# Attention probabilities of the widest steps turned by a DMA transpose instead of by TensorE

## The chip, the cores and the metric

The kernel runs on the 8 cores of one Trainium2 chip. Each core computes half of the token tiles of one of four sequences; no core talks to another. The metric is the device time in microseconds of the slowest core, the median of several executions.

## What is computed

The input `x` is [4, 1024, 512]. With `xn = layernorm(x)`:

```python
q, k, v = split(xn @ Wqkv + bqkv)            # 16 heads of 32
scores  = q @ k.T / sqrt(32) + alibi_causal  # slopes 2**(-h/2), -inf above the diagonal
s = softmax(scores) @ v @ Wo + bo
gate, up = split(xn @ w_gu.T)                # 1408 each; weights in fp4 with a scale per 128
y = (silu(gate) * up) @ w_down.T
out = x + s * silu(y / rms(y))
```

Nearly fp32 accuracy is wanted. The kernel gets it by splitting each operand of a large product into two f16 halves, hi = f16(a) and lo = f16(a - hi).

## The kernel before

**Tiles.** A core has 1024 keys and QT = 4 query tiles of 128 tokens. Attention goes in 64 steps: step s is head h = s // 4 and position n = s % 4. `TILE` is [0, 3, 1, 2], so that causal masking gives the four positions of a head widths of 256, 1024, 512 and 768 key columns (`WIDTH`). Position n = 1 is the one with 1024 columns.

**One step.** `scores` (L735) multiplies q with k into PSUM (`longs` for odd steps, `shorts` for even ones). VectorE's `masked_max` (L1061) adds the bias and the mask, writes `scores_sb` and takes the row maximum; ScalarE's `exponent` (L869) takes the exponential in place. To be multiplied with the values, the probabilities must stand with keys on the partitions, so `transposes` (L748) turns them in blocks of 128x128, in f32, on TensorE (L651), into one of two PSUM banks `pt`. A filling of a bank (up to 4 blocks) is a *unit*. ScalarE writes its hi half into `pt_sb` (`unit_to_hi`, L848), VectorE the lo half (`unit_to_lo`, L1014). Two steps later `times_values` (L753, matmuls of L764) multiplies both halves with `vals`. After a head's four positions `head_out` on VectorE (L1072) adds up and on GpSimd (L558) divides by the row sums and adds the bias.

**Filler.** The projections and the feed-forward part are cut into pieces of 4 or 3 matmuls of 512 columns (L659) and dealt over 66 steps (64 and 2 of tail) by `fill_plan`, so that each step gets about as many. The fp4 weights are decoded beside it: turned on TensorE (L680), split by ScalarE (L887, L890 or L848) and by VectorE or GpSimd.

**Order.** Every engine runs its list in order. The lists are written out by hand, one loop over the steps for each engine, and semaphores join them. On TensorE step s holds scores(s + 2), transposes(s - 1), times_values(s - 2), and the filler; for n = 0 the values come after the filler.

**SyncE's queue.** All DMAs are issued from SyncE, in order. `q4` and `k4` hold a head's q and k copied four times over the partitions (8 DMAs from SBUF to SBUF for each head, L490 and L497). The loads of head h wait until all scores of head h - 2 are there (`slot_full`, L483). `wo` (1 MB, L481) and the residual `xres` (1 MB, L503) are loaded near the end; GpSimd's `output_base` (L588) needs `xres` from step LAST - 3 = 63 on. In GpSimd's list the two first `output_base` stand ahead of the last head's `head_out`, whose result TensorE turns in `turn_output(KT - 1)` (L829) between the parts of the output projection.

```python
                late = (s - 2) % QT == 0
                if 2 <= s < STEPS + 2 and not late:
                    times_values(s - 2)
```

Of the kernel before, what the change touches and what calls it, by code (L numbers as in the profile page):

```python
# [17 lines left out]
ALU = mybir.AluOpType  # L18
# [7 lines left out]
P = 128  # L26
# [74 lines left out]
DN_LOAD = 12  # L101
SPLIT_FROM = 6
WO_AT = 53
TAIL_WEIGHTS = [1.0, 1.0]
WARM_UP = 11


def gated_attention_ffn(nc, x, wqkv, colb_t, bv, wo, bo, gu_packed, gu_scales, dn_packed, dn_scales,
# [15 lines left out]

    TILE = [i for n in range(QT // 2) for i in (n, QT - 1 - n)]
    WIDTH = [(2 * i + 2) * P for i in TILE]
    UNITS_OF = [-(-w // 512) for w in WIDTH]
    H_UNITS = sum(UNITS_OF)
    OUT_STEP = {58: 0, 60: 1, 62: 2}

    def prob_base(s):
# [95 lines left out]
    with ExitStack() as ctx:  # L227
# [27 lines left out]
        x_region = sb("x_region", [P, NT * D], F32)  # L255
        x_buf = x_region[:, :].rearrange("p (t d) -> p t d", t=NT)
        staged = x_region[:, 2048:3072].rearrange("p (c n) -> p c n", c=2)
        diag = [x_region[:, n * 1024:(n + 1) * 1024].bitcast(F16) for n in range(2)]
        gates = x_region[:, 0:QT * D].rearrange("p (t d) -> p t d", t=QT)
        wo_in = x_region[:, QT * D:QT * D + KT * D].rearrange("p (k d) -> p k d", k=KT)  # L260
        xres = x_region[:, QT * D:2 * QT * D].rearrange("p (t d) -> p t d", t=QT)
        xo = sb("xo", [P, QT, D], F32)
        scores_sb = sb("scores_sb", [P, sum(WIDTH)], F32)
        scores_of = [scores_sb[:, sum(WIDTH[:k]):sum(WIDTH[:k + 1])] for k in range(QT)]
# [1 line left out]
        q4 = sb("q4", [P, 2, TQ], F16)  # L266
        k4 = sb("k4", [P, 2, S], F16)
        pt_sb = sb("pt_sb", [P, 4, 2, 512], F16)
        dist = sb("dist", [P, S], F32)
        tf = sb("tf", [P, 2, 512], F32)  # L270
        th = sb("th", [P, 2, 512], F32)
        bv_sb = sb("bv_sb", [P, D], F32)

        code_region = sb("code_region", [P, GU_T * D // 8], U32)
# [75 lines left out]
        unit_hi = sem("unit_hi")  # L350
        unit_lo = sem("unit_lo")
        unit_used = sem("unit_used")
        o_read = sem("o_read")
        rsum_done = sem("rsum_done")
        rscale_done = sem("rscale_done")
# [82 lines left out]
        @block.sync  # L438
        def _(sp):
            def load_x(j):  # L440
                a, e = X_LOADS[j][0], X_LOADS[j][-1] + 1
                sp.dma_start(x_buf[:, a:e, :], x_t[:, a:e, :]).then_inc(x_in[j], 16)

            def load_w(piece):
                if piece == "v":
                    for k in range(KT):
                        sp.dma_start(wqkv_in[:, k, 2 * D:3 * D], wqkv[:, k, 2 * D:3 * D]).then_inc(wv_in[k], 16)
                else:
                    for c in (piece * P, D + piece * P):
                        sp.dma_start(wqkv_in[:, :, c:c + P], wqkv[:, :, c:c + P]).then_inc(w_in[piece], 16)  # L450

            load_x(0)
            load_x(1)
            sp.dma_start(ident[:, :], ident_t).then_inc(ident_in, 16)
            load_w("v")
            load_x(2)
            load_x(3)
            load_w(0)
            load_x(4)
            sp.dma_start(col[:, :], col_t).then_inc(small_in, 16)  # L460
            sp.dma_start(colb[:, :], colb_t).then_inc(small_in, 16)
            sp.dma_start(gu_in, gu_packed.bitcast(U32)).then_inc(gu_loaded, 16)
            sp.dma_start(scales_in[:, 0:GU_T * KT], gu_scales).then_inc(scales_loaded, 16)
            sp.dma_start(scales_in[:, GU_T * KT:], dn_scales).then_inc(scales_loaded, 16)
            sp.dma_start(dist[:, :], dist_t).then_inc(dist_in, 16)
            sp.dma_start(bv_sb[:, :], bv.partition_broadcast(P)).then_inc(bias_in, 16)
            for g in range(1, GROUPS):
                load_w(g)


            for h in range(HEADS):
                g, j = divmod(h, HPG)
                if h == DN_AT:
                    sp.wait_ge(codes, GU_BATCHES)
                    sp.dma_start(dn_in, dn_packed.bitcast(U32)).then_inc(dn_loaded, 16)
                    sp.dma_start(bo_sb, bo.partition_broadcast(P)).then_inc(bo_in, 16)
                if h == HEADS - 2:

                    sp.wait_ge(unit_full, unit["dec", DECS - 1] + 1)
                    sp.wait_ge(dec_lo, len(staged_no))  # L480
                    sp.dma_start(wo_in, wo).then_inc(wo_loaded, 16)  # L481
                if h >= 2:
                    sp.wait_ge(slot_full, QT * (h - 1))  # L483
                rows = slice(DH * j, DH * j + DH)
                places = [slice(DH * quarter, DH * quarter + DH) for quarter in range(4)]
                if j == 0:
                    sp.wait_ge(qk_hi, 3 * g + 2)
                    sp.wait_ge(qk_lo, 3 * g + 2)
                for quarter in range(4):
                    sp.dma_start(q4[places[quarter], h % 2, :], qk_nat[rows, g % 2, quarter // 2, 0:TQ]  # L490
                                 ).then_inc(q4_in[h % 2], 16)
                for quarter in (0, 2, 1, 3):
                    if j == 0 and quarter == 0:
                        sp.wait_ge(qk_hi, 3 * (g + 1))
                    if j == 0 and quarter == 1:
                        sp.wait_ge(qk_lo, 3 * (g + 1))
                    sp.dma_start(k4[places[quarter], h % 2, :], qk_nat[rows, g % 2, quarter % 2, TQ:TQ + S]  # L497
                                 ).then_inc(q4_in[h % 2], 16)

            sp.wait_ge(split_hi, SPLITS)  # L500
            sp.wait_ge(split_lo, SPLITS)
            x_own = x.rearrange("(n two p) d -> two p n d", two=2, p=P)[0]
            sp.dma_start(xres, x_own).then_inc(xres_in, 16)  # L503
            for n in range(QT):
                sp.wait_ge((res_even, res_odd)[n % 2], n // 2 + 1)
                sp.dma_start(out_t[:, n, :], xres[:, n, :]).then_inc(out_done, 16)
            sp.wait_ge(out_done, 16 * QT)

        @block.gpsimd
        def _(pool):  # L510
# [107 lines left out]
            for s in range(LAST + 1):  # L618
                for kind, i in ENDED[s]:
                    item(kind, i)  # L620
                if s in diag_at:
                    lay_scales(*diag_at[s])
                if s in dec_at:
                    dec_to_lo(dec_at[s])
                if s > QT and s % QT == 1 and s // QT <= HEADS:
                    head_out(s // QT - 1)
                if s == WO_AT:
                    pool.wait_ge(bo_in, 16)
                    nc.gpsimd.tensor_scalar(bo_sb, bo_sb, V_SCALE * W_SCALE, None, ALU.mult).then_inc(bias_done, 1)
                if s in (LAST - 3, LAST - 2):  # L630
                    output_base(s - (LAST - 3))
# [8 lines left out]
        def _(pe):  # L640
# [112 lines left out]
            def times_values(s):  # L753
                h, n = divmod(s, QT)
                i = TILE[n]
                if n == 0 and h >= 1:
                    pe.wait_ge(o_read, h)
                dst = ops[:, i * 2 * DH:(i + 1) * 2 * DH]
                for u, place, b0, blocks in units_of(s):
                    pe.wait_ge(unit_lo, split_no[u] + 1)  # L760
                    for b in range(blocks):
# [42 lines left out]
            for s in range(LAST):  # L804
# [2 lines left out]
                if 1 <= s <= STEPS:  # L807
                    transposes(s - 1)

                late = (s - 2) % QT == 0  # L810
                if 2 <= s < STEPS + 2 and not late:
                    times_values(s - 2)
                for n, now in enumerate(PLAN[s]):
                    piece(*now)
                    if n == 0 and prob_units(s - 1) < 2:
                        turn_beside(s)
                if s == 0:
                    scores(2)
                if 2 <= s < STEPS + 2 and late:
                    times_values(s - 2)  # L820
                if prob_units(s - 1) == 2:
                    turn_beside(s)

# [13 lines left out]
        def _(act):  # L837
# [31 lines left out]
            def exponent(s):  # L869
                h, n = divmod(s, QT)  # L870
                act.wait_ge(max_done, s + 1)
                if n == 0 and h >= 2:
                    act.wait_ge(rsum_done, h - 1)
                nc.scalar.activation(scores_of[n], scores_of[n], ACT.Exp, bias=mn[:, s % 4:s % 4 + 1], scale=-1.0,  # L874
                                     accum_out=sums[:, h % 2, TILE[n]:TILE[n] + 1]).then_inc(exp_done, 1)

            def dec_to_hi(d):

# [102 lines left out]
        def _(dve):  # L981
# [78 lines left out]

            def masked_max(s):  # L1061
                n = s % QT
                if s >= QT:
                    dve.wait_ge(unit_full, units_of(s - QT)[-1][0] + 1)
                if s >= 4:
                    dve.wait_ge(exp_done, s - 3)
# [2 lines left out]
                                               -SLOPES[s // QT] / QK_SCALE ** 2, 3e38, ALU.add, ALU.min,  # L1069
                                               mn[:, s % 4:s % 4 + 1]).then_inc(max_done, 1)  # L1070

            def head_out(h):  # L1072
                dve.wait_ge(unit_used, (h + 1) * H_UNITS)
                if h >= 1:
                    dve.wait_ge(o_norm, h)
                nc.vector.tensor_reduce(ored[:, :, :], ops[:, :].rearrange(
# [102 lines left out]
            for s in range(LAST + 1):  # L1179
                if s + 1 < STEPS:  # L1180
                    masked_max(s + 1)
                if 1 <= s <= STEPS:
                    for u, place, b0, blocks in units_of(s - 1):
                        w = blocks * P
                        unit_to_lo(u, pt_sb[:, place, 1, 0:w], pt_sb[:, place, 0, 0:w], w, 0, P_SCALE)
                for kind, i in ENDED[s]:
                    read(kind, i)
                if s > QT and s % QT == 1 and s // QT <= HEADS:
                    head_out(s // QT - 1)
                for part in SPLIT_AT.get(s - 1, []):  # L1190
                    w_to_lo(*part)
                if s in bits_at:
# [74 lines left out]
```

## Time and profile before

| | us |
|---|---|
| median of 3 runs | 262.74 (262.07 to 262.77) |
| the profiled execution | 263.36 |
| its span on core 3, the slowest | 261.6 |
| spans of the eight cores | 259.3 to 261.6 |
| TensorE busy | 243.7 (93%) |
| VectorE busy | 195.6 (75%) |
| ScalarE busy | 180.3 (69%) |
| GpSimd busy | 127.3 (49%) |

The prologue (layer norm, values, first q and k) takes about the first 47 us, the steps run from there to about 246 us, and the output projection is the rest. The profile is of core 3. A line such as L651 is the line that issued an instruction; L651 serves all fp32 transposes, and the names after it tell them apart. "Idle before" is the time in which an engine stood still just before the group's instructions, with what ended the wait. SPq is SyncE's own queue, where a row's duration is the time that issuing took, and not the transfer.

### The profile page before, as it was taken

The numbers are of one execution on the slowest core, as the hardware profiler recorded it, in microseconds if no ns is written. First come the engines' busy times: TensorE is split into PE (matmuls) and PEld (weight loads), VectorE is DVE, ScalarE is ACT, GpSimd is POOL, SyncE is SP. The second block draws the span as 40 slices with busy tenths as digits, with TensorE's granted clock in tenths as the row PEclk, the third lists the DMA queues.
The fourth block names the chain that finished last, engine by engine and source line by source line (L and its number), as shares of the span: only waits on it lengthen the run. The fifth ranks groups of instructions, "written<-read, shape, count | busy, mean of one in ns | idle before, by whom it ended". The sixth has DMA issues, their size and how long they took to land.

```text
span 261.6 us, 5547 instructions; the slowest of 8 cores (259.3 to 261.6 us)
## 1 busy us (share of the span) xinstructions
PE 243.7 (93%) x1931; PEld 144.0 (55%) x1931; DVE 195.6 (75%) x429; ACT 180.3 (69%) x378; POOL 127.3 (49%) x157
## 2 busy tenths in 40 slices
PE   6398989999897999999999999999999999999993
PEld 2134544456564655666675666665566656666541
DVE  4476976677798898877788978787879668777335
ACT  2414257668978888976887987968787679678320
POOL 1012978816677277543153955647140240305783
PEclk9869999999999999999999999999999999999999
DMA  6998401310202010232010120202033110400004
GB/s 165 297 298 182 109 3 30 91 42 21 51 11 60 4 50 16 61 98 60 12 50 23 40 60 5 60 3 63 2 97 139 49 44 17 158 5 4 3 0 160
DMA packets 14763, 17.28 MB, mean 66 GB/s; under 512 B 3088, under 2 KB 9360, under 8 KB 14608
## 3 DMA queue, kind: packets, MB, share of 16 engines
q1 hardware_dynamic: 14736, 16.93, 23.1%
q8 instruction: 16, 0.26, 0.4%
q14 instruction: 11, 0.09, 0.2%
HBM read 9.58 MB, written 1.05 MB: 41 GB/s over the span
## 4 chain that ended last, share of the span: by engine, by line
PE 69%; ACT 11%; DVE 7%; issue 6%; DMA 3%; POOL 2%; SPq 1%; ACTq 0%; DVEq 0%; POOLq 0%
PE work L659 39%; PE pt L651 11%; PE ops L764 5%; PE longs L744 3%; DMA h_region<-in_wqkv 3%; DVE pt_sb L1014 3%; ACT scores_sb L874 3%; PE pt L680 3%; ACT pt_sb L848 2%; PE work L697 2%; PE longs L778 2%; PE shorts L744 2%; ACT x_region L887 1%; PE work L778 1%; PE shorts L778 1%
## 5 line engine op out<-in xcount | busy, mean ns | idle before, releaser
L1014 DVE SCALAR_TENSOR_TENSOR pt_sb<-pt,pt_sb 128x512 f16<-128x512 f32 (+1 forms) x96 | 54.9, 598 | 28.4 <-ACT pt_sb L848 27.9
L659 PE MATMUL work<-xT,wgu_sb 128*128 128x512 f16 x264 | 64.5, 379 | 0.3 <-POOL wgu_sb L533 0.3
L874 ACT ACTIVATE scores_sb<-scores_sb,mn 128x256 f32<-128x256 f32 (+1 forms) x64 | 52.7, 824 | 2.5 <-DVE mn L1068 2.5
L848 ACT ACTIVATE pt_sb<-pt 128x512 f16<-128x512 f32 (+1 forms) x96 | 46.3, 515 | 10.4 <-PE pt L651 10.2
L651 PE MATMUL pt<-ident,scores_sb 128*128 128x128 f32 x320 | 46.3, 274 | 1.3 <-ACT x_region L887 0.6
L651 PEld LDWEIGHTS pt<-ident,scores_sb 128*128 128x128 f32 x320 | 37.1, 141 | 13.7 <-issue 4.9
L552 POOL TENSOR_TENSOR x_region<-ident,scales_in 128x512 f16<-128x512 f16 (+2 forms) x36 | 34.5, 969 | 19.3 <-DVE code_bits L1045 13.4
L659 PE MATMUL work<-xT,wqkv_sb 128*128 128x512 f16 x144 | 35.1, 379 | 0.6 <-issue 0.6
L659 PEld LDWEIGHTS work<-xT,wgu_sb 128*128 128x128 f16 x264 | 23.6, 98 | 21.7 <-issue 0.8
L1068 DVE CUSTOM_DVE_ANT_0 scores_sb<-longs,dist 128x1024 f32<-128x1024 f32 (+1 forms) x32 | 34.4, 1075 | 0.0
L659 PE MATMUL work<-wqkv_sb,h_region 128*128 128x512 f16 x132 | 31.4, 379 | 0.0
L764 PEld LDWEIGHTS ops<-vals,pt_sb 128*128 128x128 f16 x640 | 27.4, 98 | 4.5
L764 PE MATMUL ops<-vals,pt_sb 128*128 128x64 f16 x640 | 29.1, 193 | 0.0
L578 POOL TENSOR_TENSOR h_region<-th,h_region 128x512 f16<-128x512 f32 x11 | 12.8, 1163 | 33.0 <-ACT h_region L922 33.0
L659 PE MATMUL work<-wqkv_sb,xT 128*128 128x512 f16 x84 | 19.7, 385 | 1.1 <-DVE xT L1012 1.1
L659 PEld LDWEIGHTS work<-xT,wqkv_sb 128*128 128x128 f16 x144 | 13.0, 98 | 12.9 <-issue 0.8
L525 POOL TENSOR_TENSOR qk_nat<-tf,qk_nat 128x512 f16<-128x512 f32 x12 | 14.6, 1219 | 9.7 <-ACT qk_nat L867 7.6
L659 PEld LDWEIGHTS work<-wqkv_sb,h_region 128*128 128x128 f16 x132 | 12.0, 98 | 11.6
L1068 DVE CUSTOM_DVE_ANT_0 scores_sb<-shorts,dist 128x256 f32<-128x256 f32 (+1 forms) x32 | 17.5, 548 | 0.1
L744 PE MATMUL longs<-k,q 128*128 128x512 f16 x64 | 17.4, 353 | 0.0
L533 POOL TENSOR_TENSOR wgu_sb<-x_region,wgu_sb 128x512 f16<-128x512 f32 (+1 forms) x14 | 15.4, 1098 | 3.8 <-ACT wgu_sb L890 3.8
L680 PE MATMUL pt<-x_region,code_bits 128*128 128x128 f16 x132 | 13.0, 218 | 3.7 <-DVE wgu_sb L1014 2.3
(87 smaller groups left out, 343.7 us busy)
## 6 DMA issues: line engine op xcount, KB each, us to landing
k<-qk_nat SPq DMA_DIRECT2D x64, 64.0 KB, 2.0
h_region<-in_wqkv SPq DMA_DIRECT2D x12, 256.0 KB, 8.2
q<-qk_nat SPq DMA_DIRECT2D x64, 32.0 KB, 1.9
x_region<-in_x SPq DMA_DIRECT2D x3, 512.0 KB, 9.3
x_region<-in_wo SPq DMA_DIRECT2D x1, 1024.0 KB, 5.3
x_region<-in_x SPq DMA_DIRECT2D x1, 1024.0 KB, 5.2
out<-x_region SPq DMA_DIRECT2D x4, 256.0 KB, 2.2
code_region<-in_gu_packed SPq DMA_DIRECT2D x1, 704.0 KB, 9.1
```

What stands on the lines that cost most here:

```text
L525: nc.gpsimd.tensor_tensor(qk_nat[:, buf, 1, cols], tf[:, i % 2, :], qk_nat[:, buf, 0, cols], ALU.subtract).then_inc(qk_lo, 1)
L533: nc.gpsimd.tensor_tensor(lo, staged[:, n % 2, 0:dec_width(d)], hi, ALU.subtract).then_inc(dec_lo, 1)
L552: nc.gpsimd.tensor_tensor(diag[k % 2][:, q * n * P:(q + 1) * n * P].rearrange("p (b e) -> p b e", b=n), ident16[:, :].unsqueeze(1).broadca ...
L651: mm = nc.tensor.transpose(pt[u % 2][:, i * P:(i + 1) * P], source(i), ident[:, :])
L659: mm = nc.tensor.matmul(dst, *terms[i], start=(i == 0), stop=(i == n - 1))
L680: mm = nc.tensor.matmul(pt[u % 2][:, b * P:(b + 1) * P], codes_of, diag[k % 2][:, block * P:(block + 1) * P], start=True, stop=True)
L744: mm = nc.tensor.matmul(slots[s % 2][:, c:e], q4[:, h % 2, i * P:(i + 1) * P], k4[:, h % 2, c:e], start=True, stop=True)
L764: mm = nc.tensor.matmul(dst, pt_sb[:, place, c, b * P:(b + 1) * P], vals[:, t, h * 2 * DH:(h + 1) * 2 * DH], start=(t == 0 and c == 0), st ...
L848: nc.scalar.activation(dst, src, ACT.Copy, scale=scale).then_inc(unit_hi, 1)
L874: nc.scalar.activation(scores_of[n], scores_of[n], ACT.Exp, bias=mn[:, s % 4:s % 4 + 1], scale=-1.0, accum_out=sums[:, h % 2, TILE[n]:TILE ...
L1014: nc.vector.scalar_tensor_tensor(out=dst, in0=src, scalar=scale, in1=hi, op0=ALU.mult, op1=ALU.subtract).then_inc(unit_lo, 1)
L1068: nc.vector.tensor_tensor_reduce(scores_of[n], slots[s % 2][:, 0:WIDTH[n]], dist[:, S - WIDTH[n]:S], -SLOPES[s // QT] / QK_SCALE ** 2, 3e3 ...
```

## The change

For the positions listed in `DMA_TURNED = (1,)`, one step in four, the units are gone (`UNITS_OF` is 0). ScalarE writes the hi half of the whole row block, 128x1024, from `scores_sb` to `p_rows`; VectorE writes the lo half behind it; SyncE turns the 128x2048 f16 in one DMA transpose to `p_turned` (16 blocks of 128x128); and TensorE multiplies from there four steps after the scores' exponential instead of two (`DMA_LAG`). Each position has one `p_rows` and one `p_turned`, so ScalarE's next write waits for the DMA of the head before, and the next DMA for that head's value product.

```diff
+DMA_TURNED = (1,)
+LAG, DMA_LAG = 2, 4
...
-    UNITS_OF = [-(-w // 512) for w in WIDTH]
+    UNITS_OF = [0 if n in DMA_TURNED else -(-w // 512) for n, w in enumerate(WIDTH)]
...
+    LAG_OF = [DMA_LAG if n in DMA_TURNED else LAG for n in range(QT)]
+    HEAD_DONE = max(n + LAG_OF[n] for n in range(QT))
...
+        th = x_region[:, 3072:4096].rearrange("p (c n) -> p c n", c=2)
...
-        wo_in = x_region[:, QT * D:QT * D + KT * D].rearrange("p (k d) -> p k d", k=KT)
-        xres = x_region[:, QT * D:2 * QT * D].rearrange("p (t d) -> p t d", t=QT)
+        rings = wgu_sb[:, :, :, :, :].rearrange("p r c k n -> p r (c k n)").bitcast(F32)
+        wo_in = rings[:, 0, :].rearrange("p (k d) -> p k d", k=KT)
+        xres = rings[:, 1, :].rearrange("p (t d) -> p t d", t=QT)
...
-                if h == HEADS - 2:
-
-                    sp.wait_ge(unit_full, unit["dec", DECS - 1] + 1)
-                    sp.wait_ge(dec_lo, len(staged_no))
+                if h == HEADS - 1:
+
+                    sp.wait_ge(work_full, number["up", 7] + 1)
                     sp.dma_start(wo_in, wo).then_inc(wo_loaded, 16)
...
-            sp.wait_ge(split_hi, SPLITS)
-            sp.wait_ge(split_lo, SPLITS)
+            def turn_probabilities(s):
+
+                sp.wait_ge(p_lo, dma_turned(s) + 1)
+                if s >= QT:
+                    sp.wait_ge(p_used, dma_turned(s - QT) + 1)
+                sp.dma_start_transpose(p_turned[s % QT][:, :, :], p_rows[s % QT][:, :]).then_inc(p_in[s % QT], 16)
+
+            load_head(0)
+            load_head(1)
+            for s in range(STEPS):
+                if s % QT in DMA_TURNED:
+                    turn_probabilities(s)
+                if s % QT == 0 and s // QT + 2 < HEADS:
+                    load_head(s // QT + 2)
+
+            sp.wait_ge(work_full, number["up", 9] + 1)
             x_own = x.rearrange("(n two p) d -> two p n d", two=2, p=P)[0]
             sp.dma_start(xres, x_own).then_inc(xres_in, 16)
...
+                if n in DMA_TURNED:
+                    pe.wait_ge(p_in[n], 16 * (h + 1))
+                    blocks = WIDTH[n] // P
+                    for t in range(blocks):
+                        for c in range(2):
+                            mm = nc.tensor.matmul(dst, p_turned[n][:, c * blocks + t, :],
+                                                  vals[:, t, h * 2 * DH:(h + 1) * 2 * DH],
+                                                  start=(t == 0 and c == 0), stop=(t == blocks - 1 and c == 1))
+                    mm.then_inc(p_used, 1)
...
+                if n in DMA_TURNED:
+                    act.wait_ge(exp_done, s + 1)
+                    if s >= QT:
+                        act.wait_ge(p_in[n], 16 * h)
+                    nc.scalar.activation(p_rows[n][:, 0:WIDTH[n]], scores_of[n], ACT.Copy,
+                                         scale=P_SCALE).then_inc(p_hi, 1)
...
+            def rows_to_lo(s):
+                n, w = s % QT, WIDTH[s % QT]
+                dve.wait_ge(p_hi, dma_turned(s) + 1)
+                nc.vector.scalar_tensor_tensor(out=p_rows[n][:, w:2 * w], in0=scores_of[n], scalar=P_SCALE,
+                                               in1=p_rows[n][:, 0:w], op0=ALU.mult,
+                                               op1=ALU.subtract).then_inc(p_lo, 1)
...
             def head_out(h):
                 dve.wait_ge(unit_used, (h + 1) * H_UNITS)
+                dve.wait_ge(p_used, (h + 1) * len(DMA_TURNED))
...
+                    if (s - 1) % QT in DMA_TURNED:
+                        rows_to_lo(s - 1)
```

To make room in SBUF, the feed-forward's scratch `th` moves into `x_region`, and `wo_in` and `xres` into the rings of the decoded weights, which are free once the last products that read them have run. That changes what their loads wait for; `wo` now stands one head later in the queue, and `xres` behind the last transpose.

**The order on TensorE**, before, in a stretch without decoding, from the scores of position 2 on (`shorts` 512 are the scores of position 2, `longs` 512 and 256 those of position 3, `shorts` 256 and then `longs` 512 x2 the next head's positions 0 and 1; `pt<-ident,scores_sb` are transposes of probabilities, `ops` are values):

```order
L744 MATMUL shorts<-k,q 128x512
L651 MATMUL pt<-ident,scores_sb 128x128 x6
L764 MATMUL ops<-vals,pt_sb 128x64 x8
L659 MATMUL work<-xT,wgu_sb 128x512 x8
L744 MATMUL longs<-k,q 128x512
L744 MATMUL longs<-k,q 128x256
L651 MATMUL pt<-ident,scores_sb 128x128 x2
L764 MATMUL ops<-vals,pt_sb 128x64 x12
L659 MATMUL work<-xT,wgu_sb 128x512 x8
L744 MATMUL shorts<-k,q 128x256
L651 MATMUL pt<-ident,scores_sb 128x128 x8
L659 MATMUL work<-xT,wgu_sb 128x512 x8
```

and with the change, at the same place:

```order
L778 MATMUL shorts<-k,q 128x512
L685 MATMUL pt<-ident,scores_sb 128x128 x6
L807 MATMUL ops<-vals,pt_sb 128x64 x8
L693 MATMUL work<-xT,wgu_sb 128x512 x8
L778 MATMUL longs<-k,q 128x512
L778 MATMUL longs<-k,q 128x256
L685 MATMUL pt<-ident,scores_sb 128x128 x2
L798 MATMUL ops<-vals,p_turned 128x64 x16
L807 MATMUL ops<-vals,pt_sb 128x64 x12
L693 MATMUL work<-xT,wgu_sb 128x512 x8
L778 MATMUL shorts<-k,q 128x256
```

The 8 transposes behind the scores of width 256 are gone, and the 16 value matmuls of position 1 stand in the step that follows the next head's position 0, right behind its two transposes and ahead of the 12 of position 3.

**The order on SyncE at the end**, before:

```order
L481 DMA x_region<-in_wo 128x2048
L490 DMA q<-qk_nat 32x512 x4
L497 DMA k<-qk_nat 32x1024 x4
L490 DMA q<-qk_nat 32x512 x4
L497 DMA k<-qk_nat 32x1024 x4
L503 DMA x_region<-in_x 128x4x512
L506 DMA out<-x_region 128x512 x4
```

and with the change:

```order
L510 DMA q<-qk_nat 32x512 x4
L517 DMA k<-qk_nat 32x1024 x4
L525 DMA_TRANSPOSE p_turned<-p_rows 128x16x128
L501 DMA wgu_sb<-in_wo 128x2048
L510 DMA q<-qk_nat 32x512 x4
L517 DMA k<-qk_nat 32x1024 x4
L525 DMA_TRANSPOSE p_turned<-p_rows 128x16x128 x3
L537 DMA wgu_sb<-in_x 128x4x512
L540 DMA out<-wgu_sb 128x512 x4
```

In each head the transpose stands behind the eight loads for the head after next. The residual's load, which stood behind the last head's loads and a wait for the splits of `Wo`, is now behind the last three transposes, that of step 61 among them.

## Rows read from the trace of the kernel before

**Rows 1.** The page's first part: busy time of each engine
```profile
PE 243.7 (93%) x1931; PEld 144.0 (55%) x1931; DVE 195.6 (75%) x429; ACT 180.3 (69%) x378; POOL 127.3 (49%) x157
```

**Rows 2.** Windows of the main loop: busy us (x instructions) of each engine
```profile
60.00:105.00 45.00, 41.61 (x368) 25.30 (x364) 38.49 (x84) 38.97 (x83) 29.44 (x33) 1.00 0.11 29
105.00:240.00 135.00, 134.03 (x1206) 85.35 (x1206) 106.83 (x249) 106.66 (x234) 56.50 (x83) 1.00 0.18 51
```

**Rows 3.** Chain of waits, 60 to 240 us: start us, us, what
```profile
96.99 0.97 ACT pt_sb L848 x2
...
131.34 0.87 PE pt L651 x8
132.21 1.73 PE work L659 x8
```

**Rows 4.** Groups by line and form: busy us, mean ns | idle before, releaser
```profile
L651 PE MATMUL pt<-ident,scores_sb 128*128 128x128 f32 x320 | 46.3, 274 | 1.3 <-ACT x_region L887 0.6 <-DVE pt_sb L1014 0.2
L1014 DVE SCALAR_TENSOR_TENSOR pt_sb<-pt,pt_sb 128x512 f16<-128x512 f32 x64 | 42.8, 688 | 23.4 <-ACT pt_sb L848 23.2
...
L848 ACT ACTIVATE pt_sb<-pt 128x512 f16<-128x512 f32 x64 | 35.9, 585 | 8.7 <-PE pt L651 8.6
...
L874 ACT ACTIVATE scores_sb<-scores_sb,mn 128x1024 f32<-128x1024 f32 x16 | 18.3, 1144 | 1.1 <-DVE mn L1068 1.1
...
L1003 DVE SCALAR_TENSOR_TENSOR wqkv_sb<-h_region,wqkv_sb 128x512 f16<-128x512 f32 x12 | 9.3, 785 | 0.8 <-ACT wqkv_sb L841 0.8
...
L841 ACT ACTIVATE wqkv_sb<-h_region 128x512 f16<-128x512 f32 x12 | 7.4, 628 | 7.6 <-DMA h_region<-in_wqkv 7.6
```

**Rows 5.** Waits, 60 to 240 us: us in total, times, longest
```profile
DVE pt_sb L1014 <- ACT pt_sb L848: 24.9, 39, 1.9
```

**Rows 6.** Timeline of SyncE's queue: start us, us, what
```profile
116.62 2.37 SPq L490 DMA_DIRECT2D q<-qk_nat  x4
...
199.99 2.36 SPq L490 DMA_DIRECT2D q<-qk_nat  x4
202.39 2.43 SPq L497 DMA_DIRECT2D k<-qk_nat  x4
210.89 2.36 SPq L490 DMA_DIRECT2D q<-qk_nat  x4
...
224.49 0.38 SPq L503 DMA_DIRECT2D x_region<-in_x  x1
```

**Rows 7.** Timeline around one head's loads, other engines
```profile
199.00 1.15 ACT L874 ACTIVATE scores_sb<-scores_sb,mn 128x1024 f32<-128x1024 f32 x1 [0.37 <-DVE mn L1068]
...
200.01 0.51 PE L764 MATMUL ops<-vals,pt_sb 128*128 128x64 f16 x12
...
202.89 0.08 DVE L1068 DVE_READ_ACCUMULATOR2_ANT mn<- 128x1 f32 x1
```

**Rows 8.** DMA issues: KB each, median us from issue to landing
```profile
k<-qk_nat SPq DMA_DIRECT2D x64, 64.0 KB, 2.0
...
q<-qk_nat SPq DMA_DIRECT2D x64, 32.0 KB, 1.9
...
x_region<-in_x SPq DMA_DIRECT2D x1, 1024.0 KB, 5.2
...
code_region<-in_dn_packed SPq DMA_DIRECT2D x1, 352.0 KB, 3.3
```

**Rows 9.** Timeline of the end, 236 to 262 us
```profile
237.27 0.08 DVE L1068 DVE_READ_ACCUMULATOR2_ANT mn<- 128x1 f32 x1
...
239.99 1.27 POOL L594 TENSOR_TENSOR tf<-x_region,code_region 128x512 f32<-128x512 f32 x1
...
246.33 0.45 POOL L570 TENSOR_TENSOR xo<-xo,bv_sb 128x128 f32<-128x128 f32 x1
...
248.62 0.60 PE L651 MATMUL pt<-ident,xo 128*128 128x128 f32 x4
...
254.57 1.27 POOL L637 TENSOR_TENSOR x_region<-xo,x_region 128x512 f32<-128x512 f32 x1
```

## What the change should do, said before it ran

> **What bounds the kernel now.** I read the page first. TensorE is busy 93% of the span, VectorE 75% and ScalarE 69% [rows 1], so TensorE looks like the bound. The main loop cut into windows says it more exactly. From 105 to 240 us TensorE is busy 134.0 of 135 us, while VectorE and ScalarE have 106.8 and 106.7, that is 79%. From 60 to 105 us it is busy 41.6 of 45, with VectorE and ScalarE at 38.5 and 39.0, or 86% [rows 2]. There the chain of waits leaves TensorE for ScalarE's and VectorE's queues, as in the first row of [rows 3]. Later in the loop it runs for long stretches through TensorE alone, with the eight transposes of a 1024-wide step taking 0.87 us of it (the second row), next to eight filler matmuls at 1.73 (the third). So three quarters of the loop would follow a shorter TensorE list, and one quarter only partly.
>
> **TensorE's list.** 16 heads lose 8 of the f32 transposes each, 128 of the 320 in the first of [rows 4]. A mean there is 274 ns, but neighbours overlap; the chain's row gives what a group of eight takes from the list, 0.87 us. 16 x 0.87 = **13.9 us** go, none of it hidden. The 16 value matmuls of the step stay and move two steps later.
>
> **ScalarE and VectorE.** ScalarE drops 32 hi writes of 512 columns from PSUM, 0.585 us each or 18.7 in all, and gains 16 copies of 1024 columns from SBUF. The nearest rows are the exponential of 1024 columns, 1.144, and twice a copy of 512 from SBUF, 2 x 0.628. I take 1.1, so 17.6: no change. VectorE drops 32 lo writes of 0.688 (22.0) and gains 16 of 1024 columns with both operands in SBUF; the nearest row for such an operation is L1003 at 0.785 for 512 columns, so at most 1.57, and I take 1.4, 22.4 in all: no change either. All of these durations are in [rows 4]. In favour of the change, VectorE today stands idle 24.9 us for ScalarE's hi half [rows 5]; for a 1024-wide step that half will be written a step earlier.
>
> **What is given back.** The two engines keep their work in a shorter loop. Their share in the last 135 us rises from 79% to 106.8 / 125 = 85%, and in the first 45 to 94%. At 86% TensorE idled 3.4 of 45 us [rows 2]. If the later part came to idle at that rate, it would lose 9.4 us against 1.0 today, 8.4 more, and if the early part gained nothing, 3.5 more: 12 us at worst, 0 at best. The early stretch has more than a high share against it (the decoding and the q and k splits stand beside it), and the new order loosens the PSUM chain. I take **5 us**: half of the early 3.5, the rest later.
>
> **The transpose and SyncE's queue.** This decides the sign. A head's eight loads keep SyncE's queue issuing for 204.82 - 199.99 = 4.8 us [rows 6]. The transpose stands behind them. Its input would be ready earlier: the exponential starts at 199.00 and ends at 200.15, ScalarE's copy ends near 201.3, VectorE is free at 202.97 [rows 7] and takes 1.4, so 204.4, 4.4 us after the loads began. So the transpose is issued 4.8 us after them. TensorE wants the result when the next head's loads begin: at 200.01 it runs the 12 value matmuls of position 3 [rows 7], at 199.99 the loads start [rows 6], and the 16 of position 1 now stand right ahead of those 12. Eight heads took 210.89 - 116.62 = 94.3 us [rows 6], 11.8 each; less 0.87 and with 0.3 given back, 11.2. That leaves 11.2 - 4.8 = **6.4 us** from the issue of the transpose to its landing.
>
> The trace has no DMA transpose. Its 512 KB lie between a plain load of 352 KB, 3.3 us, and one of 1 MB, 5.2 [rows 8], so 3.8 as a plain transfer: the lower end. The upper end takes the 16 blocks of 128x128 (32 KB each) as if each were issued like a k load, 2.43 / 4 = 0.61 us [rows 6], with the last landing after 1.9 [rows 8]: 11.6. I take 5.5, nearer to the plain one because it is one instruction, with 3 of it as SyncE's issue (between a plain 0.6 and the 9.7 of sixteen). By this the wait on TensorE is covered with 0.9 us to spare: cost 0. That cover is thin. Where the landing takes T over 6.4, TensorE stalls; since a stall also moves the next loads back, each head loses (T - 6.4) / 2. A second chain takes over for long T, because `p_rows` and `p_turned` are single: landing, ScalarE's next copy 1.1, VectorE's lo 1.4, some 0.7 in their queues, next transpose. The head then takes T + 3.2.
>
> The Trainium skill (DMA: Bandwidth & Descriptors, Latency and other measured facts) gives a measured 261 GB/s for DMA transposes with a non-contiguous middle dimension. By that, an estimate, 512 KB move in 2.0 us and the wait would cost 0 as well.
>
> **The loads that moved.** `wo` is issued behind the transpose of step 49, about 3 us after 204.8, and lands by 213; ScalarE first reads it in step 53, a little after: 0. The residual is different. It was issued at 224.49 [rows 6] and GpSimd used it from 239.99 [rows 9]. Now it stands behind the transpose of step 61. In the old times, VectorE is done with the scores ahead of `rows_to_lo` at 237.35 [rows 9], so the halves are there at 238.8; with 3 us of issue and 5.2 of load [rows 8] the residual lands at 247.0. Then GpSimd does two output bases (four operations of 1.27, with gaps 5.1), and the last head's three small ones (1.25): 253.4. Today these end at 246.33 + 0.45 = 246.8, and TensorE turns them at 248.62 on schedule [rows 9]. TensorE would stand 253.4 - 248.6 = **4.8 us**, and all behind it moves. With an issue of 0.6 this is 2.4.
>
> **Sum.** The profiled execution took 263.4 us (span 261.6), 0.6 above the median of 262.7. 263.4 - 13.9 + 5 + 0 + 4.8 = 259.3; less the 0.6, **258.7 us**.
>
> **Rivals.**
> - *The landing is just too slow* (slower). T between 6.4 and about 10. At T = 8.5 each of 15 heads loses 1.05, or 15.8, and the end about 1.5 more: 276. It decides from the T at which the net gain of 4.0 is eaten, 6.4 + 2 x 4.0 / 15 = 6.9 us. For it: the margin is 0.9 us, on a T that no row shows. Against: 64 KB from SBUF to SBUF land in 2.0 [rows 8].
> - *The blocks go one after another* (much slower). At T = 11.6 a head takes 14.8, 3.6 over: 54 us, and with a queue busy for 9.7 instead of 3 the end loses some 6 more. 258.7 + 60 = 319. For it: nothing here shows that one instruction moves 16 blocks at the pace of a plain copy. A rule speaks for this side: the Trainium skill (VectorE: DVE Perf Modes, The three transpose paths) puts a 128x128 block at 1309 ns by DMA against 390 ns on TensorE. By an estimate from it, 16 in a row are 20.9 us, a head 24.1, and the kernel near 452.
> - *The engines behind eat the gain*: all 12 us are given back, 265.7. For it the 94% in the early stretch, against it the idle time of [rows 5].
> - *The residual is in time*, because the issue is short or GpSimd is less late than I think: 254.
>
> A change that does not do what it says can be left out: the order shows the transposes gone.
>
> **How the numbers follow.** My forecast's case has 0.44 (its own range 253 to 262), the residual in time 0.06, the slow landing 0.22, the blocks in series 0.20, the engines behind 0.08. The measurement can tell about 0.3% from no change, 0.8 us. Faster is the first but for a little, and the second: 0.48. Same is 0.06, from the first and the last. Slower is 0.46. The range goes from 252 to 290, which takes in T up to about 10, and leaves most of the series case out.
>
> **What would show it.** TensorE's transposes of probabilities at 192 instead of 320. The transpose's row: issue near 3 us, landing near 5.5. If right, the value matmuls from `p_turned` don't wait on the DMA, except perhaps in the last head; the loads of q and k come every 11.2 us; and between 236 and 250 GpSimd waits for the residual, then TensorE for `turn_output`. If TensorE waits in each head for `p_turned`, a landing over 6.4 us makes the prediction wrong. If it waits on ScalarE and VectorE instead, the give-back was mis-sized. If the end does not stretch, the residual's term is wrong.

## The result and the profile after

The changed kernel takes 1.0634 times the time of the one before, with a 95% interval of 1.0613 to 1.0655: 16.7 us more, some 279.4. Three of its six executions took 286 to 290 us, with the cores of one die at a lower granted clock, and like all such executions they are left out of the numbers. The forecast was 258.7, faster by 4. The profiled execution took 278.96, with a span of 277.2 on core 4.

Busy time of each engine, from the page, which answers to [rows 1]:

```profile
PE 236.5 (85%) x1803; PEld 130.2 (47%) x1803; DVE 202.0 (73%) x413; ACT 181.5 (65%) x362; POOL 139.9 (50%) x157
```

TensorE's busy time fell by 7 us, and from 93% to 85% of a longer span. The main loop in the windows of [rows 2]:

```profile
60.00:105.00 45.00, 37.65 (x334) 22.09 (x335) 40.11 (x79) 37.12 (x76) 32.00 (x33) 1.00 0.36 74
105.00:240.00 135.00, 122.84 (x1057) 71.30 (x1055) 106.99 (x227) 102.83 (x212) 63.25 (x78) 1.00 0.40 86
```

In neither is any engine busy more than 91% of the time: TensorE 37.7 of 45 and 122.8 of 135, VectorE 40.1 and 107.0, ScalarE 37.1 and 102.8. TensorE idles 19.5 us in these 180, against 4.4 before. The groups that answer to [rows 4], with those of the new lines:

```profile
L685 PE MATMUL pt<-ident,scores_sb 128*128 128x128 f32 x192 | 30.0, 276 | 5.1 <-ACT scores_sb L919 3.0 <-DVE pt_sb L1065 1.9
L1128 DVE SCALAR_TENSOR_TENSOR p_rows<-scores_sb,p_rows 128x1024 f16<-128x1024 f32 x16 | 24.4, 1528 | 0.0
...
L925 ACT ACTIVATE p_rows<-scores_sb 128x1024 f16<-128x1024 f32 x16 | 16.9, 1058 | 2.4 <-DMA p_turned<-p_rows 2.0
...
L1065 DVE SCALAR_TENSOR_TENSOR pt_sb<-pt,pt_sb 128x512 f16<-128x512 f32 x32 | 22.0, 687 | 10.5 <-ACT pt_sb L893 10.3
...
L1065 DVE SCALAR_TENSOR_TENSOR pt_sb<-pt,pt_sb 128x256 f16<-128x256 f32 x32 | 13.4, 418 | 20.4 <-ACT pt_sb L893 20.4
...
L798 PE MATMUL ops<-vals,p_turned 128*128 128x64 f16 x256 | 10.1, 193 | 1.1 <-DMA p_turned<-p_rows 1.1
```

The work is as forecast: 192 transposes in place of 320, the copy at 1.058 us (1.1 forecast), the lo half at 1.528 (1.4). What is new is the idle time in the last row of VectorE's, 20.4 us ahead of the halves of 256 columns. There are 32 of them, one for each 256-wide step and one for the second unit of each 768-wide step, and all of this idle time lies ahead of those of the 256-wide steps. The same group of the kernel before:

```profile
L1014 DVE SCALAR_TENSOR_TENSOR pt_sb<-pt,pt_sb 128x256 f16<-128x256 f32 x32 | 13.4, 419 | 5.0 <-ACT pt_sb L848 4.7
```

VectorE's idle time ahead of the halves of 512 columns fell, from 23.4 us for 64 of them [rows 4] to 10.5 for 32. Together the two groups stood idle 28.4 us before and 30.9 with the change.

The DMAs, KB and median us from issue to landing, with those of the new kind:

```profile
wgu_sb<-in_wo SPq DMA_DIRECT2D x1, 1024.0 KB, 8.5
...
wgu_sb<-in_x SPq DMA_DIRECT2D x1, 1024.0 KB, 7.5
...
p_turned<-p_rows SPq DMA_TRANSPOSE x16, 4.3
```

The transpose lands 4.3 us after its issue, where 5.5 was forecast and 6.4 would have done, and TensorE waits 1.1 us for it in the whole kernel (L798 above). SyncE's queue, answering to [rows 6]:

```profile
117.12 3.26 SPq L510 DMA_DIRECT2D q<-qk_nat  x4
...
204.55 2.43 SPq L510 DMA_DIRECT2D q<-qk_nat  x4
207.02 2.49 SPq L517 DMA_DIRECT2D k<-qk_nat  x4
210.39 1.88 SPq L525 DMA_TRANSPOSE p_turned<-p_rows  x1
...
214.70 3.17 SPq L510 DMA_DIRECT2D q<-qk_nat  x4
...
247.60 0.99 SPq L537 DMA_DIRECT2D wgu_sb<-in_x  x1
```

A head has 97.6 / 8 = 12.2 us between its loads (117.12 to 214.70), where 11.2 was forecast and 11.8 was before. The last head's loads begin 3.8 us later than before; everything behind them takes 277.2 - 214.7 = 62.5 us, where it took 50.7. So 4 us were lost before the last head's loads and 12 after them.

Where a head's time goes is seen in the timeline of one (start us, us, what):

```profile
130.01 1.14 ACT L919 ACTIVATE scores_sb<-scores_sb,mn 128x1024 f32<-128x1024 f32 x1
...
131.28 1.06 ACT L925 ACTIVATE p_rows<-scores_sb 128x1024 f16<-128x1024 f32 x1
...
132.24 0.37 ACT L893 ACTIVATE pt_sb<-pt 128x256 f16<-128x256 f32 x1
...
132.64 0.42 DVE L1065 SCALAR_TENSOR_TENSOR pt_sb<-pt,pt_sb 128x256 f16<-128x256 f32 x1 [1.20 <-ACT pt_sb L893]
...
134.38 1.16 POOL L612 TENSOR_TENSOR h_region<-x_region,h_region 128x512 f16<-128x512 f32 x1 [6.43 <-ACT h_region L973]
...
134.84 1.78 DVE L1128 SCALAR_TENSOR_TENSOR p_rows<-scores_sb,p_rows 128x1024 f16<-128x1024 f32 x1
...
135.50 2.15 POOL L567 TENSOR_TENSOR wgu_sb<-x_region,wgu_sb 128x512 f16<-128x512 f32 x1
...
136.55 0.41 DVE L1121 CUSTOM_DVE_ANT_0 scores_sb<-shorts,dist 128x256 f32<-128x256 f32 x1
...
137.02 0.10 PEld L778 LDWEIGHTS shorts<-k,q 128*128 128x128 f16 x1 [0.63 <-DVE mn L1121]
```

ScalarE runs the exponential of the 1024-wide step, then its copy, and only then the hi half of the 256-wide step before it (132.24). VectorE waits 1.20 us for this half. Behind it come its reads, the maximum, and the lo half of the rows, which takes 1.78 us here, behind a GpSimd operation (L612) that began 0.46 us before it. The next maximum starts at 136.55, and TensorE stands 0.63 us for it at 137.02. VectorE's wait comes back in 15 of the 16 heads, and is over 1 us in 13 of them; before, it was over 1 us in one.

And the end:

```profile
255.18 1.26 POOL L628 TENSOR_TENSOR tf<-x_region,code_region 128x512 f32<-128x512 f32 x1 [8.43 <-issue]
...
261.22 0.45 POOL L604 TENSOR_TENSOR xo<-xo,bv_sb 128x128 f32<-128x128 f32 x1
...
261.73 1.11 PE L685 MATMUL pt<-ident,xo 128*128 128x128 f32 x4 [5.65 <-POOL xo L604]
...
262.63 6.09 PE L821 MATMUL longs<-wo_sb,xT 128*128 128x512 f16 x18
```

GpSimd stood 8.43 us for the residual, which landed at 255.1, worked through both output bases, and gave TensorE the last head's output at 261.7, which had stood 5.65 us for it. The 18 matmuls behind this took 6.09 us. The same 18 before:

```profile
249.06 4.05 PE L778 MATMUL longs<-wo_sb,xT 128*128 128x512 f16 x18
```

Over the seven microseconds behind the stand, from 261.7 to 268.7, TensorE's granted clock was 0.64 of full speed, so it was at its lower level, 1.2 instead of 2.4 GHz, for part of them. For the same work before it was 1.00. That is two more microseconds.

### The profile page after: what moved, and what is told of

Read it like the earlier page. It is cut to its first block, busy times and chain, and to the rows that moved or that the text cites. A ratio compares the mean times of both kernels' runs of the same rounds, so it can differ in the third digit from the quotient of the medians.

```text
span 277.2 us, 5257 instructions; the slowest of 8 cores (271.7 to 277.2 us)
## 1 busy us (share of the span) xinstructions
PE 236.5 (85%) x1803; PEld 130.2 (47%) x1803; DVE 202.0 (73%) x413; ACT 181.5 (65%) x362; POOL 139.9 (50%) x157
## 4 chain that ended last, share of the span: by engine, by line
PE 29%; DVE 28%; issue 16%; ACT 13%; DMA 7%; POOL 3%; SPq 2%; DVEq 0%; ACTq 0%; POOLq 0%
PE work L693 16%; ACT scores_sb L919 7%; DVE scores_sb L1121 7%; DVE p_rows L1128 6%; PE pt L685 3%; DMA wgu_sb<-in_wo 3%; ACT pt_sb L893 3%; DMA h_region<-in_wqkv 3%; DVE pt_sb L1065 3%; PE longs L821 3%; DVE code_bits L1096 2%; PE work L731 2%; DVE ored L1137 2%; PE pt L714 2%; DMA p_turned<-p_rows 2%
## 5 line engine op out<-in xcount | busy, mean ns | idle before, releaser
L1065 DVE SCALAR_TENSOR_TENSOR pt_sb<-pt,pt_sb 128x256 f16<-128x256 f32 (+1 forms) x64 | 34.1, 553 | 30.9 <-ACT pt_sb L893 30.8
L586 POOL TENSOR_TENSOR x_region<-ident,scales_in 128x512 f16<-128x512 f16 (+2 forms) x36 | 37.4, 1051 | 15.6 <-DVE code_bits L1096 10.5
L685 PE MATMUL pt<-ident,scores_sb 128*128 128x128 f32 x192 | 30.0, 276 | 5.1 <-ACT scores_sb L919 3.0
L893 ACT ACTIVATE pt_sb<-pt 128x256 f16<-128x256 f32 (+1 forms) x64 | 29.1, 479 | 3.4 <-PE pt L685 3.2
L685 PEld LDWEIGHTS pt<-ident,scores_sb 128*128 128x128 f32 x192 | 22.7, 141 | 15.4 <-ACT scores_sb L919 4.8
L612 POOL TENSOR_TENSOR h_region<-x_region,h_region 128x512 f16<-128x512 f32 x11 | 12.8, 1160 | 28.2 <-ACT h_region L973 28.2
L1128 DVE SCALAR_TENSOR_TENSOR p_rows<-scores_sb,p_rows 128x1024 f16<-128x1024 f32 x16 | 24.4, 1528 | 0.0
L595 POOL TENSOR_SCALAR rscale<-rsum 128x4 f32<-128x4 f32 x16 | 9.1, 570 | 24.1 <-DVE rsum L1140 23.1
L807 PE MATMUL ops<-vals,pt_sb 128*128 128x64 f16 x384 | 19.0, 193 | 0.2 <-DVE ored L1137 0.2
L567 POOL TENSOR_TENSOR wgu_sb<-x_region,wgu_sb 128x512 f16<-128x512 f32 (+1 forms) x14 | 16.4, 1173 | 4.5 <-ACT wgu_sb L941 4.5
L807 PEld LDWEIGHTS ops<-vals,pt_sb 128*128 128x128 f16 x384 | 16.6, 98 | 4.4 <-DVE ored L1137 0.7
```

Source lines behind the costliest of these rows:

```text
L567: nc.gpsimd.tensor_tensor(lo, staged[:, n % 2, 0:dec_width(d)], hi, ALU.subtract).then_inc(dec_lo, 1)
L586: nc.gpsimd.tensor_tensor(diag[k % 2][:, q * n * P:(q + 1) * n * P].rearrange("p (b e) -> p b e", b=n), ident16[:, :].unsqueeze(1).broadca ...
L685: mm = nc.tensor.transpose(pt[u % 2][:, i * P:(i + 1) * P], source(i), ident[:, :])
L807: mm = nc.tensor.matmul(dst, pt_sb[:, place, c, b * P:(b + 1) * P], vals[:, t, h * 2 * DH:(h + 1) * 2 * DH], start=(t == 0 and c == 0), st ...
L893: nc.scalar.activation(dst, src, ACT.Copy, scale=scale).then_inc(unit_hi, 1)
L1065: nc.vector.scalar_tensor_tensor(out=dst, in0=src, scalar=scale, in1=hi, op0=ALU.mult, op1=ALU.subtract).then_inc(unit_lo, 1)
```

## The experiments

Ratios are to the kernel before, in the same job.

**e1_residual_early.** The residual's load behind the transpose of step 53.

```diff
+                if s == STEPS - QT - 6:
+                    sp.wait_ge(work_full, number["up", 9] + 1)
+                    x_own = x.rearrange("(n two p) d -> two p n d", two=2, p=P)[0]
+                    sp.dma_start(xres, x_own).then_inc(xres_in, 16)
```

> The residual is loaded behind the transpose of step 53 instead of behind that of step 61; nothing else moves. In the changed kernel GpSimd waits 8.4 us for it and TensorE then 5.65 us for the last head's output, after which TensorE's granted clock is low. Theory 'residual': both waits go, and with them 6 to 9 us: about 271 to 274 us. Rival 'the end is late for another reason' (the last DMA transpose, or ScalarE's and VectorE's lists): no more than 2 us go.

Measured 271.7 us, 1.0347 [1.0296, 1.0399], against 1.0634: 7.5 us less. GpSimd's and TensorE's waits of the end are gone. TensorE now waits 2.9 us for transposes, where it waited 1.1.

**e2_copy_behind_unit.** ScalarE's copy behind the unit of the step before.

```diff
                         unit_to_hi(u, pt_sb[:, place, 0, 0:blocks * P], blocks * P, 0, P_SCALE)
+                if s < STEPS and s % QT in DMA_TURNED:
+                    rows_to_hi(s)
```

> ScalarE's copy of a 1024-wide step to p_rows stands behind the hi half of the step before it (256 columns), not ahead of it. Theory 'order': the copy (1.06 us) delays that half and with it VectorE's list in every head; VectorE's idle time for the 256-wide halves falls from 20.4 us to about the 5.0 of the kernel before, and the kernel gains 6 to 14 us: 266 to 274. Rival 'DMA': the loop is long because of the transposes' landings or their traffic: less than 2 us change. Rival 'VectorE's lo half at 1.53 us': less than 3 us change.

Measured 270.8 us, 1.0298 [1.0249, 1.0347]: 8.8 us less. VectorE's group of 256 columns now:

```profile
L1069 DVE SCALAR_TENSOR_TENSOR pt_sb<-pt,pt_sb 128x256 f16<-128x256 f32 x32 | 13.4, 419 | 4.7 <-ACT pt_sb L893 4.3
```

Its idle time is what it was before the change, and the rival that put the loss on the longer lo half is out, since that half is still 1.43 us.

**e3_both.**

> Both edits. If the two costs lie in different places they add: 258 to 266 us. If the two are one chain, no better than the better of them alone.

Measured 263.3 us, 1.0009 [0.9978, 1.0040]: 16.4 us less than the change, where 7.5 and 8.8 make 16.3. The two costs lie in different places and add up, within the noise, to the whole loss against the kernel before. But this only brings the kernel back to where it was. In its waits ScalarE stands for `Wo`:

```profile
ACT wo_sb L887 <- DMA wgu_sb<-in_wo: 2.8, 1, 2.8
```

**e4_no_transpose.** The change without its DMA transposes: `p_rows` goes to TensorE unturned.

> The changed kernel without its 16 DMA transposes: TensorE takes p_rows as it stands (the turning is left out), with the same waits for VectorE's half and the same order in all lists. Theories 'order' and 'residual': within 4 us of the changed kernel (the residual still waits for step 61's halves, though it no longer shares the queue with a transpose), 275 to 280. Rival 'DMA': falls by 10 us or more, to under 270.

Measured 275.6 us, 1.0473 [1.0414, 1.0532]: 4.2 us less. So with the lists as they were, the transposes did cost something, about a quarter of the loss: the waits for some landings are gone, ScalarE no longer waits for `Wo`, and the residual's load starts at 243.66 instead of 247.60. It is not a pure measure, since ScalarE's copy now waits for the value product of the head before, 3.1 us in all. "DMA" as the main cause falls.

**b1_before_residual_late.** The other way round: in the kernel before, the residual's load alone made late.

```diff
+            sp.wait_ge(unit_lo, split_no[unit["p", STEPS - 3, 1]] + 1)
             x_own = x.rearrange("(n two p) d -> two p n d", two=2, p=P)[0]
```

> The kernel before with one wait more: the residual's load stands until VectorE has written the halves of step 61, which is about where the change puts it. Nothing of the transposes is changed. Theory 'residual': it lands 5 us or more after GpSimd's first output base wants it, and the kernel takes 4 to 9 us more: 267 to 272. Rival 'GpSimd's lateness costs only because the changed loop is late': under 2 us.

Measured 268.8 us, 1.0215 [1.0175, 1.0254]: 5.7 us more. Its waits (us, times, longest):

```profile
POOL tf L595 <- issue: 6.0, 1, 6.0
...
PE pt L652 <- POOL xo L571: 3.7, 1, 3.7
```

The residual's place alone costs this, in a kernel in which nothing else was touched. TensorE stands 3.7 us, and the 18 matmuls behind it take 5.74 us instead of 4.05.

**e5_wo_early_too.** e3 with `Wo` loaded one head earlier and the residual behind the transpose of step 49.

```diff
-                if h == HEADS - 1:
+                if h == HEADS - 2:
...
-                if s == STEPS - QT - 6:
+                if s == STEPS - 3 * QT - 2:
```

> As e3_both, with Wo's load one head earlier (behind the transpose of step 45) and the residual's behind that of step 49. In e3_both ScalarE waits 2.8 us for Wo, and the chain of waits holds 9.0 us of its load. If that is where e3_both loses at the end what it gains in the loop: 3 to 5 us less than e3_both, 258 to 260. If the chain only touches it: no change, 263.

Measured 259.0 us, 0.9853 [0.9824, 0.9882]: 4.1 us less than e3, and faster than both kernels. Its windows, as [rows 2]:

```profile
60.00:105.00 45.00, 39.27 (x363) 22.88 (x362) 40.05 (x82) 38.87 (x81) 32.84 (x34) 1.00 0.37 76
105.00:240.00 135.00, 127.83 (x1124) 76.20 (x1122) 111.44 (x235) 107.11 (x224) 68.01 (x85) 1.00 0.47 97
```

TensorE idles 12.9 us in the 180, against 4.4 before.

**e9_no_transpose_mended.** e5 without its DMA transposes.

> e5 without its DMA transposes; TensorE takes p_rows as it stands, so that the turning is left out. What the transposes cost by their landing and by their traffic: TensorE waits 1.3 us for them in e5. Theory 'DMA is cheap': 0 to 3 us less than e5, 256 to 259. Rival 'traffic slows the engines': 5 us or more less.

Measured 259.1 us, 0.9838 [0.9814, 0.9863], the same as e5 to about 1 us. With the copy and the two loads in their new places, the transposes' landing and traffic together cost nothing that can be measured.

**e7_little_lo.** e5 with VectorE's lo half cut to 64 columns in 15 heads.

> As e5, with VectorE's lo half cut from 1024 to 64 columns in 15 of the 16 heads (the rest of the lo half is left out). It takes some 1.2 us of 15 x 1.37 each from VectorE. Theory 'the engines behind TensorE now bound the loop': 8 to 16 us less than e5. If TensorE bounds it: under 3 us less.

Measured 253.3 us, 0.9630 [0.9606, 0.9654]: 5.9 us less than e5, below the 8 to 16 of the theory and above the 3 of its rival, so VectorE's list bounds a part of the loop and not all of it. The window from 105 to 240:

```profile
105.00:240.00 135.00, 129.97 (x1146) 78.28 (x1145) 96.39 (x231) 105.74 (x223) 61.10 (x86) 1.00 0.47 97
```

**e12_little_hi_and_lo.** ScalarE's copy cut as well.

> As e7, and ScalarE's copy too is cut from 1024 to 64 columns in 15 of the 16 heads (most of both halves is left out). It takes some 0.95 us x 15 = 14 us from ScalarE on top of e7's 18 from VectorE. Theory 'ScalarE's and VectorE's lists hold back what TensorE's could give': the rest of the 13.9 us comes, 1 to 4 us under e7, 249 to 252. If only VectorE's list counts: the same as e7 within 1 us, 253. If TensorE's list bounds e7: also 253, with TensorE busy all of the loop.

Measured 249.4 us, 0.9488 [0.9467, 0.9509]: 3.7 us less than e7.

```profile
60.00:105.00 45.00, 41.44 (x379) 24.20 (x378) 40.27 (x91) 38.94 (x85) 32.74 (x39) 1.00 0.38 78
105.00:240.00 135.00, 132.38 (x1158) 79.70 (x1156) 98.38 (x233) 97.30 (x221) 63.59 (x89) 1.00 0.47 96
```

TensorE is back at 41.4 of 45 and 132.4 of 135, nearly as full as before the change (41.6 and 134.0). Against the kernel before, 13.5 us are gone, and 13.9 were taken from its list. So nearly all that the removed transposes free can be had, when ScalarE's and VectorE's lists let it through; as they are, e5 gets 3.9 of it. One thing is not separated: no run makes the same two cuts in the kernel before, where TensorE stood idle 4.4 us in the 180, so some of these 13.5 us might have been had there too.

**e6_halves_last.** e5 with both halves of a 1024-wide step at the end of their step's lists.

```diff
-                    if (s - 1) % QT in DMA_TURNED:
-                        rows_to_lo(s - 1)
...
+                if 1 <= s <= STEPS and (s - 1) % QT in DMA_TURNED:
+                    rows_to_lo(s - 1)
                 for part in SPLIT_AT.get(s - 1, []):
```

> As e5, with both halves of a 1024-wide step at the end of their step's list: ScalarE's copy behind the first reads and the decoding, VectorE's lo half behind the reads and head_out. They have two steps to spare, what they now stand ahead of has not. Theory 'the place in the list costs, not the work': 2 to 5 us less than e5. Rival: the landing comes too late for TensorE and takes it back: 0 to 5 us more.

Measured 262.0 us, 0.9951 [0.9933, 0.9969]: 2.6 us more than e5. The gain did not come. The rival's mechanism did not come either, as TensorE has no wait for the landing on this core. What is new is VectorE's wait for the later copy:

```profile
DVE p_rows L1133 <- ACT p_rows L928: 4.4, 6, 1.7
```

From 60 to 105 us TensorE is busy 38.0 us, against 39.3 in e5. Behind the 256-column half the copy is well placed, at the end of the list it is not; ScalarE's and VectorE's moves were not tried apart.

**e8_turn_last.** e5 with the decoding's turns at the end of the step behind a 1024-wide one.

> As e5, with the decoding's turns in the steps behind a 1024-wide one at the end of TensorE's step, as before the change, where the change has moved them behind the first piece of filler. In e3_both TensorE waits 4.4 us there for VectorE to free the bank. If those waits are a cost: 1 to 3 us less than e5. If they are only where TensorE meets VectorE's delay: the same within 1 us.

Measured 260.5 us, 0.9913 [0.9886, 0.9940]: 1.6 us more than e5, and TensorE still waits 4.0 us for VectorE's lo half of the decoded weights there. Neither number of the expectation came. Moving the turns does not remove the waits, so these are where TensorE meets VectorE's delay; where the 1.6 us come from is not shown.

**e11_lag_three.** e5 with `DMA_LAG` at 3.

> e5 with the value product of a 1024-wide step three steps behind instead of four. The step is near 3 us, and in e5 the landing is little ahead of its use, so the product would stand some 1 to 2 us for it in each head, a part of which the other lists take back. If the cover is as thin as the forecast had it: 8 to 25 us more than e5, 267 to 284. If there is a step to spare: the same within 1 us.

Measured 292.0 us, 1.1078 [1.1022, 1.1134]: 32 us more than e5, above the range. In its waits:

```profile
PE ops L799 <- DMA p_turned<-p_rows: 23.0, 14, 3.7
```

TensorE stands for the landing in nearly every head. The fourth step is needed; the cover that it gives is not a luxury.

## Why the prediction was wrong

**TensorE's list: right.** 13.9 us were to go, and with most of the work of both halves left out (e12) the kernel is 13.5 us faster.

**ScalarE and VectorE: right in size, wrong in place.** The copy was costed at "no change", since it takes as long as the two hi writes that it replaces. It takes as long, but it stands elsewhere: ahead of the hi half of the 256-wide step, for which VectorE waits in order. The 24.9 us of [rows 5] were named as idle time that the change would shorten, and for the halves of 512 columns it did. But the row of VectorE's halves of 256 columns would have shown that these were nearly on time before (5.0 us of idle) and had something to lose. VectorE's idle time there grew by 15.4 us, and the copy's place cost the kernel 8.8 (e2), more than the whole gain of 4.0 that was forecast. This is the step that failed first: the prediction followed the loads, the transpose and the product to whoever waits for them, but not what ScalarE's copy was put in front of.

**What is given back: too small.** 5 us were taken, between 0 and 12. In e5, with the copy and both loads in a good place, 10 of the 13.9 are given back, 5.9 to VectorE's lo half and 3.7 more to ScalarE's copy (e7, e12). The rival "the engines behind eat the gain" had 0.08, with all 12 us given back; its mechanism is what is left in the best version. In the changed kernel itself the last head's loads began 3.8 us late, though 14 heads had by then taken 12.2 us from TensorE's list.

**The transpose and SyncE's queue: right.** It was to land in 5.5 us with 0.9 to spare; it landed in 4.3, and its wait costs nothing in e5 (e9). The Trainium skill's 1309 ns for a 128x128 block by DMA (VectorE: DVE Perf Modes, The three transpose paths) made, by the forecast's estimate, 20.9 us of 16 blocks in a row; the trace shows 4.3 for the 16 in one instruction, 0.27 a block. The rival "the blocks go one after another", with 0.20, is out, and so is "the landing is just too slow": the time came out at its 276 and more, but not by its mechanism. That 279.4 lies inside the range of 252 to 290 is therefore luck, as the range was drawn up to there for a slow landing. That the cover is thin was right, too: with one step less it is gone (e11).

**The loads that moved: one right, mis-sized, and one wrong.** The residual's wait was forecast at 4.8 us from rows of the end. Alone, in the old kernel, it costs 5.7 (b1), and in the changed one 7.5 (e1). TensorE's stand was 5.65 us, near the 4.8, with a load of 7.5 us in place of 5.2. What the sum left out is the lower clock behind the stand, 2.0 us for the 18 matmuls in the changed kernel (6.09 less 4.05) and 1.7 in b1. `Wo`'s move was put at 0, with a landing by 213. It was issued at 212.31, its load took 8.5 us in place of 5.3, and it landed at 220.8; ScalarE waits for it (1.7 us, 2.8 in e3), and moving it, with the residual, back in the queue is worth 4.1 us (e5).

Sum of the steps that missed, from 258.7: 8.8 for the copy's place, about 5 more given back, 2.7 for the residual (7.5 less 4.8), 4.1 for `Wo`'s place, make 279.3. This lists where the loss went and is no second proof of it: the give-back is what is left of the 13.9 in e5, and the other terms are the steps from the changed kernel to e5, so the sum has to meet the 279.4. What it does test is that the copy's and the residual's costs add (e3), to within the intervals of about 1 us.

**What stays open.** Why the two loads of 1 MB took 8.5 and 7.5 us where they took 5.3 and 5.2. The profiled cores alone mislead here, as the cores differ. Over all eight, `Wo`'s load took 4.8 to 6.7 us in the kernel before and 7.0 to 8.5 in the changed one. In the two kernels without the transposes it took 4.7 to 6.5 (e4) and 5.4 to 6.8 (e9), so its longer load goes with the transposes, though by which means is not shown. The residual's load is not so clear: 5.2 to 7.4 us before, 5.9 to 8.2 with the change, and still 5.2 to 8.4 in e4. What `Wo`'s new place and the residual's second move are worth apart is not known, since e5 makes both. Which engine's wait in e5 counts most was not split further than e7 and e12.

## What to carry to other kernels

Of a step that moves between engines, cost not only how long its instruction takes but what it is put in front of in an in-order list: the price is read from the idle time of whoever waits for the next entry, group by group and shape by shape. An engine at 99% gives only as much as the ones at 80% can follow; before removing work from the first, ask by leaving out work on the others what they hold back. And a load that is moved behind another transfer in a queue must be checked against the first instruction that reads it and against all that is queued behind that reader.

## What the runs showed of the hardware

VectorE's lo half of the rows, with both operands in SBUF, took between 1.218 and 2.052 us in the changed kernel for the same 1024 columns. It is short when it starts first, and then a GpSimd operation beside it is long, as here in the changed kernel, where L604 takes 1.44 us and had a mean of 0.458 before (its line was L570):

```profile
121.70 1.22 DVE L1128 SCALAR_TENSOR_TENSOR p_rows<-scores_sb,p_rows 128x1024 f16<-128x1024 f32 x1
...
121.80 1.44 POOL L604 TENSOR_TENSOR xo<-xo,bv_sb 128x128 f32<-128x128 f32 x1
```

and it is long when GpSimd was first, as in the head shown further up: L612 began at 134.38 and ended at 135.54, and the lo half from 134.84 on took 1.78 us. The two end one after the other rather than side by side. The Trainium skill says so (SBUF — State Buffer, Terms): VectorE and GpSimd arbitrate for one pair of ports, held for a whole instruction. The trace agrees. Operations of the decoding met it as well: from 50 us on the long ones of L1096 on `code_region` all stand beside a GpSimd operation, and their mean is 0.861 us, where it was 0.544 before (L1045).

A DMA transpose of 512 KB from SBUF to SBUF took SyncE 1.9 us to issue (1.3 to 2.7), and landed 4.3 us after the issue's start, in a narrow band (4.2 to 5.2).
